# E as high and low products of the spread rows, behind the level-64 gram product

## The edit

For every build but the first, GpSimd splits gc and bp into an FP32R high part and the FP32R remainder, spreads each of the four for both sequences in one instruction, and TensorE forms E as the sum of two FP32R products with an FP32R copy of the block-diagonal matrix. The products move from before QK to behind the level-64 gram product (`join_y(2)`), ahead of KS. ScalarE's copies of E move behind the second tanh of the queries, ahead of the scaling of the gated rows.

```diff
 def broadcast_rows(b):
-    spread_done.wait(pe, build, 2 + b + 1)
+    spread_done.wait(pe, build, 2 + b + 1 if build == 0 else 4)
...
+    pe.wait_ge(block_kept, 1)
+    mm(bank, lhsT=block_r[:], rhs=spread_hi[:, b], start=True, stop=False)
+    mm(bank, lhsT=block_r[:], rhs=spread_lo[:, b], start=False, stop=True).then_inc(spread_ready.sem, 1)
...
                 if run:
                     turn_h(2, chain)
-                if run and build is not None:
-                    for b in range(B):
-                        broadcast_rows(b)
                 if run:
...                  QK of both sequences
                     join_y(2, chain)
+                    if build is not None:
+                        for b in range(B):
+                            broadcast_rows(b)
                     for b in range(B if stateful(chain) else 0):
...                  KS
 # ScalarE
                     tanh(qT[bp_][:, 0:2], 2, 2, build)
-                    for b in range(B):
-                        keep_coef(build, b)
                 if run:
                     copy_hn(2)
...
                     tanh(qT[bp_][:, 2:4], 4, 2, build)
+                    for b in range(B):
+                        keep_coef(build, b)
 # GpSimd
+def spread_gram(g, to):
+    tt(out=to[:, :, 0:BLK * BLK].rearrange("p b (t s) -> p b t s", t=BLK),
+       in0=g[:].unsqueeze(2).broadcast_to([P, B, BLK, BLK]),
+       in1=sel.unsqueeze(2).unsqueeze(1).broadcast_to([P, B, BLK, BLK]), op=ALU.mult).then_inc(spread_done.sem, 1)
...
+if run and build is not None:
+    gc_done.wait(pool, build, 2)
+    spread_ready.wait(pool, build - 1, 2)
+    nc.gpsimd.tensor_copy(gc_hi[:], gc[:]).then_inc(gc_split.sem, 1)
+    gc_split.wait(pool, build, 1)
+    tt(out=gc_lo[:], in0=gc[:], in1=gc_hi[:], op=ALU.subtract).then_inc(gc_split.sem, 1)
+    spread_gram(gc_hi, spread_hi)
+    gc_split.wait(pool, build, 2)
+    spread_gram(gc_lo, spread_lo)
...  the same for bp, with spread_beta
```

More of the change, by code:

```diff
@@ L117, in wait, with value @@
             eng.wait_ge(self.sem, v)
+class FromOne(Signal):
+    def value(self, step, k):
+        return super().value(step - 1, k)
 def group_start(step):
@@ L166, in build_program @@
         gbd = sb("gbd", B, P)
+        spread_hi, spread_lo = (sb(n, B, BLK * BLK + GRP * BLK, dtype=F32R) for n in ("spread_hi", "spread_lo"))
+        gc_hi, gc_lo = (sb(n, B, BLK, dtype=F32R) for n in ("gc_hi", "gc_lo"))
+        bp_hi, bp_lo = (sb(n, B, GRP, dtype=F32R) for n in ("bp_hi", "bp_lo"))
+        block_r = sb("block_r", P, dtype=F32R)
         state = sb("state", B, GRP * D)
@@ L312, in build_program @@
             sig("dmask_done", 2), sig("sk_done", 1), sig("spread_done", 4), sig("ttf_done", 2))
+        gc_split, bp_split, block_kept = FromOne(sem("gc_split"), 2), FromOne(sem("bp_split"), 2), sem("block_kept")
         sub_done, hx_done, sp_done, og_done, rs_done, on_done = (
@@ L639, in broadcast_rows @@
                         y_added.wait(pe, chain - 2, 1)
-                    mm(e_bank(build, b)[:, 0:spread.shape[2]], lhsT=blockdiag, rhs=spread[:, b], start=True, stop=True)\
-                        .then_inc(spread_ready.sem, 1)
+                    bank = e_bank(build, b)[:, 0:spread.shape[2]]
+                    if build == 0:
+                        mm(bank, lhsT=blockdiag, rhs=spread[:, b], start=True, stop=True).then_inc(spread_ready.sem, 1)
+                        return
+                    pe.wait_ge(block_kept, 1)
+                    mm(bank, lhsT=block_r[:], rhs=spread_hi[:, b], start=True, stop=False)
+                    mm(bank, lhsT=block_r[:], rhs=spread_lo[:, b], start=False, stop=True).then_inc(spread_ready.sem, 1)
                 def turn_kv(tile, i, signal):
@@ L1183, in _ @@
             act.wait_ge(ld_small, 16)
+            act.wait_ge(ld_cst, 16)
+            fn(block_r[:], blockdiag, ACT.Copy).then_inc(block_kept, 1)
             schedule(emit)
@@ L1603, in form_sub, with spread_beta @@
                        in1=nb.unsqueeze(3).broadcast_to([P, GRP, BLK // 2, n]), op=ALU.mult).then_inc(sub_done.sem, 1)
+                def spread_gram(g, to):
+                    tt(out=to[:, :, 0:BLK * BLK].rearrange("p b (t s) -> p b t s", t=BLK),
+                       in0=g[:].unsqueeze(2).broadcast_to([P, B, BLK, BLK]),
+                       in1=sel.unsqueeze(2).unsqueeze(1).broadcast_to([P, B, BLK, BLK]), op=ALU.mult).then_inc(spread_done.sem, 1)
+                def spread_beta(g, to):
+                    tt(out=to[:, :, BLK * BLK:].rearrange("p b (h t) -> p b h t", h=GRP),
+                       in0=g[:].unsqueeze(3).broadcast_to([P, B, GRP, BLK]),
+                       in1=sel.unsqueeze(1).unsqueeze(1).broadcast_to([P, B, GRP, BLK]), op=ALU.mult).then_inc(spread_done.sem, 1)
                 def mask_rows():
@@ L1622, in emit @@
                     inverse_sigma(chain - 2)
-                if build is not None:
+                if chain is None:
                     for b in range(B):
@@ L1635, in emit @@
                            in1=sel.unsqueeze(1).broadcast_to([P, GRP, BLK]), op=ALU.mult).then_inc(spread_done.sem, 1)
+                if run and build is not None:
[7 more added lines that the diff above has]
+                    spread_gram(gc_lo, spread_lo)
+                    bp_done.wait(pool, build, 1)
+                    nc.gpsimd.tensor_copy(bp_hi[:], bp[:]).then_inc(bp_split.sem, 1)
+                    bp_split.wait(pool, build, 1)
+                    tt(out=bp_lo[:], in0=bp[:], in1=bp_hi[:], op=ALU.subtract).then_inc(bp_split.sem, 1)
+                    spread_beta(bp_hi, spread_hi)
+                    bp_split.wait(pool, build, 2)
+                    spread_beta(bp_lo, spread_lo)
                 if run:
```

## The program it belongs to

```python
def step(Sstate, inp):
    q_t, k_t, v_t, a_t, b_t = inp
    Sstate = Sstate * a_t[..., None, None]
    v_pred = jnp.einsum('bhk,bhkv->bhv', k_t, Sstate)
    delta = (v_t - v_pred) * b_t[..., None]
    Sstate = Sstate + jnp.einsum('bhk,bhv->bhkv', k_t, delta)
    o_t = jnp.einsum('bhk,bhkv->bhv', q_t, Sstate)
    return (Sstate, o_t)
...
o = o * rsqrt(mean(o * o) + EPS) * out_norm_w * silu(x @ g_w.T)
x = layernorm(x + o @ o_w.T)
x = layernorm(x + ffn(x))
```

## The kernel as it stood

| what | value |
|---|---|
| median of three runs | 640.15 us (637.83 to 642.52) |
| profiled execution | 641.7 us, span 639.9 us |
| busy share of TensorE, VectorE, ScalarE, GpSimd | 90%, 83%, 69%, 48% |
| E's products on TensorE, FP32, 320 columns | 64 records, 433 ns median |
| spread of gc / of bp on GpSimd, one sequence | 620 / 291 ns median |
| products on GpSimd over 512 elements a partition (HT) | 1272 ns mean |
| ScalarE's waits for E | 4.0 us in 11 waits |
| VectorE's waits of PT for QK | 9.8 us in 32 waits |

### Profiler output for the unedited kernel

The page is one execution under the profiler, slowest core; times in us unless marked ns, Lnnn a source line. Parts: engine busy times, 40 slices in busy tenths (PEclk is TensorE's granted clock), DMA queues, the critical chain, the costliest instruction groups (busy, mean ns, idle before and its releaser), DMA issues.

```text
span 639.9 us, 15536 instructions
## 1 busy us (share of the span) xinstructions
PE 578.6 (90%) x5073; PEld 477.7 (75%) x5073; DVE 530.2 (83%) x2040; ACT 443.9 (69%) x1526; POOL 307.2 (48%) x376
## 2 busy tenths in 40 slices
PE   6568799999989999999899999998999896999995
PEld 6556677776867787768687877686778673999995
DVE  3987989898989899989798989898989986546554
ACT  3437688888776888887768888877688794552331
POOL 2535353836473638364736383647363623143332
PEclk9768999999999999999899999999999997999998
DMA  7332020001010101020111100010000040000000
GB/s 229 125 69 70 3 64 11 22 20 59 33 53 22 57 18 27 15 63 28 49 27 50 27 21 21 8 35 21 21 23 20 8 198 1 2 1 1 18 18 33
DMA packets 15536, 25.43 MB, mean 40 GB/s; under 512 B 4704, under 2 KB 9184, under 8 KB 15072
## 3 DMA queue, kind: packets, MB, share of 16 engines
q1 hardware_dynamic: 15456, 24.44, 13.0%
HBM read 21.75 MB, written 1.11 MB: 36 GB/s over the span
## 4 chain that ended last, share of the span: by engine, by line
issue 48%; POOL 30%; PE 17%; DVE 2%; ACT 1%; POOLq 1%; DMA 0%; SPq 0%; DVEq 0%; ACTq 0%
POOL sub L1602 8%; PE bank L827 6%; POOL gated L1678 4%; POOL rms L1584 3%; PE bank L843 3%; POOL DT L1612 3%; POOL spread L1628 3%; POOL kk L1660 2%; POOL HT L1642 2%; POOL sub L1650 2%; POOL spread L1633 1%; PE bank L505 1%; POOL wg_lo L1683 1%; PE bank L524 1%; PE bank L785 1%
## 5 line engine op out<-in xcount | busy, mean ns | idle before, releaser
L1269 DVE SCALAR_TENSOR_TENSOR conv<-bank,w_conv,conv 128x256 f32<-128x256 f32 x288 | 125.2, 478 | 15.0 <-ACT conv L887 13.3
L1667 POOL TENSOR_TENSOR HF<-zsub,cst 128x256 f32<-128x256 f32 x32 | 22.4, 721 | 156.9 <-DVE zsub L1311 156.9
L1307 DVE TENSOR_TENSOR zprod<-sub,zsub 128x20 f32<-128x20 f32 (+15 forms) x512 | 76.3, 191 | 0.0
L1311 DVE TENSOR_REDUCE zsub<-zprod 128x4 f32<-128x20 f32 (+15 forms) x512 | 74.8, 188 | 0.0
L887 ACT ACTIVATE conv<-bank,w_conv 128x256 f32<-128x256 f32 x96 | 44.5, 469 | 36.3 <-PE bank L505 28.9
L505 PE MATMUL bank<-xb_hi,w_hi 128*128 128x262 f32 x192 | 64.4, 335 | 5.8 <-ACT bank L1018 5.8
L524 PE MATMUL bank<-wo,OT 128*128 128x256 f32 x256 | 61.6, 385 | 0.0
L505 PE MATMUL bank<-xb_lo,w_hi 128*128 128x262 f32 x192 | 56.5, 294 | 0.0
L505 PE MATMUL bank<-xb_hi,w_lo 128*128 128x262 f32 x192 | 56.1, 292 | 0.0
L1642 POOL TENSOR_TENSOR HT<-HF,DT 128x512 f32<-128x512 f32 x32 | 40.1, 1272 | 30.8 <-ACT HF L1009 27.7
L1602 POOL TENSOR_TENSOR sub<-coef 128x256 f32<-128x256 f32 (+1 forms) x64 | 54.0, 863 | 0.0
(11 more groups left out here) (178 smaller groups left out, 1833.7 us busy)
## 6 DMA issues: line engine op xcount, KB each, us to landing
DT<-cum_rows SPq DMA_DIRECT2D x16, 512.0 KB, 4.9
w_raw<-wqkvT SPq DMA_DIRECT2D x3, 768.0 KB, 4.6
wg_raw<-wgT SPq DMA_DIRECT2D x4, 512.0 KB, 3.9
wo<-owT SPq DMA_DIRECT2D x4, 512.0 KB, 3.9
gx<-gram SPq DMA_DIRECT2D x16, 64.0 KB, 2.1
x_res<-xtok SPq DMA_DIRECT2D x2, 512.0 KB, 6.0
ff_all<-wgateT SPq DMA_DIRECT2D x1, 1024.0 KB, 4.7
ff_all<-wupT SPq DMA_DIRECT2D x1, 1024.0 KB, 6.8
```

The lines of the kernel that those rows point to most:

```text
L1269: stt(out=conv[:, m], in0=view[:, :, HALO - i:XW - i], scalar=w_conv[:, bj * TILES + m, TAPS - 1 - i:TAPS - i], in1=conv[:, m], op0=ALU.mu ...
L1307: tt(out=zprod[:, b, :, 0:t + 1], in0=sub[:, b, :, t, 0:t + 1], in1=zsub[:, b, :, 0:t + 1], op=ALU.mult).then_inc(z_prod.sem, 1)
L1311: nc.vector.tensor_reduce(zsub[:, b, :, t + 1], zprod[:, b, :, 0:t + 1], AX.X, ALU.add)\
```

## On the chip

New time over old: 1.0279, so slower.

The changed kernel takes 657.47 us (656.44 to 661.26, six runs) against 640.1 us of the kernel before on the same chips: a ratio of 1.0279, with a 95% interval of 1.0241 to 1.0316. It is slower by about 17 us. The profiled execution has a span of 654.7 us.

What follows compares the result with a forecast made beforehand. VectorE was taken to set the pace; about 0.6 us in some 11 steps, less some 0.3 us in four without KS, nothing in a group's last chunk, made 3 to 6 us slower: 643.5 us, range 635 to 651.

Steps and rivals of the forecast that it cites:

- the wait from which it was summed, VectorE's for the gate: VectorE wants the gate's tanh at 228.46, ScalarE ends it near 229.1: about 0.6 us wait in 11 or so steps.
- GpSimd's later work costs nothing: On GpSimd, sub's first half is ready near 219.6, before VectorE's substitution starts at 222.5; claimed cost: nothing.
- R as early as before: On VectorE, R still starts near 218.5: W2 comes about 0.45 us earlier, but E ahead of KS gives it back.
- ScalarE's delay: On ScalarE, the late copy of E delays the gated rows' scaling (218.0, not 216.29); about 1.1 us remain at the gate's tanh.
- The split's own work on GpSimd: GpSimd does about 2.3 us more per step, but the spread rows are in time; claimed cost: nothing.

## Afterwards

### Why the prediction was wrong

The forecast was 643.5 us, between 635 and 651, with the likeliest case a small loss. The kernel took 657.47 us, 1.0279 times the kernel before. That the forecast pointed to a loss at all was luck: the wait from which it was summed, VectorE's for the gate, did not come.

**The main cause.** E is the product that gives every partition its gram block, and times within a step are counted from VectorE's gram mask. Moving E behind the level-64 product makes ScalarE copy E about 3 us later in a step (at 9.71 us instead of 6.68). GpSimd forms sub, the coefficients of the substitution, about 2.3 us later; before, it was still busy with other work when the copy was made. Sub then lies on top of VectorE's silu of the queries and its first substitution products. These VectorE instructions and the GpSimd instructions read two operands from SBUF each, and they hold each other up. With the large sub products cut to one head of four, and E, its copies and the products behind it as late as in the changed kernel, the kernel took 644.28 us: about 13 of the 17 us are gone, and VectorE is busy 11.1 us less. With the split kept and E put back to its old place it took 635.49 us. With only a later start of sub added to the kernel before, it took 664.88 us, 23 us more than without it, and VectorE waited for sub only 1.6 us of that.

Three of the steps suffer in another way as well. They form w_lo, the low part of the next group's weights, on GpSimd between the two halves of sub. w_lo takes 3.45 us, moves with sub, and now lies on the silu, which it did not before.

**The step that failed: GpSimd's later work costs nothing.** The prediction asked only whether sub would be ready before VectorE needs it. That was answered rightly: sub starts late, but VectorE waits for no sub product in the changed kernel's waits. What was not asked is what VectorE runs meanwhile. The two silus went from 1.28 to 2.20 us in the first chunk of a head group (three of the four) and from 2.71 to 3.70 us in a step with w_lo, and the first substitution products from 0.23 to 1.1 us in both. The kernel before already showed the sign: its w_lo step has silus of 2.7 us, and its GpSimd square root (kk) takes 2.14 us beside the silu instead of 0.7.

The Trainium skill, "SBUF — State Buffer", section "Who interferes with whom", says that a VectorE instruction with two SBUF inputs contends with a GpSimd instruction that reads SBUF; by its section "Summary: rules for kernel authors" the one issued second is blocked until the first ends. The traces agree: the silu, bp (-beta/|k|^2) and zprod (the substitution products) grew (two SBUF inputs), while the reductions (one input, 74.8 us in all, before and after) and the taps (one operand in PSUM, 478 ns) did not. bp shows it most plainly. VectorE and GpSimd in the changed kernel:

```profile
213.71 0.84 DVE L1389 SCALAR_TENSOR_TENSOR bp<-beta,kk 128x8 f32<-128x8 f32 x1
214.48 0.99 DVE L1288 SCALAR_TENSOR_TENSOR conv<-bank,w_conv,conv 128x256 f32<-128x256 f32 x2
```

```profile
213.48 1.06 POOL L1627 TENSOR_TENSOR spread_lo<-gc_lo,cst 128x512 fp32r<-128x512 f32 x1
```

bp has eight elements a partition and ends at 214.55, as the spread does at 214.54. In a step with w_lo, products of R on VectorE, which read one operand from PSUM, run beside w_lo's 3.45 us and keep their 0.34 us each.

Two inputs are not the only case that the traces show. kk on VectorE, a TENSOR_SCALAR of two elements with one SBUF input, took 345 ns in the mean before, when it ran beside the spread of gc, and 204 ns after. One cast with one input, xb_hi, took 1.29 us beside sub in the changed kernel, where the others took about 0.43.

**R as early as before: missed by 0.3 us.** R is VectorE's first instruction on KS, the product of the state and the keys. The prediction let the product of queries and keys (QK) start 1 us sooner, the level-64 product come 0.45 us sooner, and E give this back ahead of KS in about 0.6 us. QK does start earlier, but the last level-64 product gained only 0.30 us (8.91 us into the step instead of 9.21), and from the start of E to KS it is 0.69 us. So KS starts 9.80 us into the step instead of 9.41, and R 10.86 instead of 10.58. With the split kept and E in its old place R starts at 10.27; against that, E ahead of KS costs 0.6 us in nine of the eleven steps with KS and under 0.1 us in the other two. All waits of R for KS together rose from 1.1 to 8.6 us. The kernel with sub cut to one head still takes 8.8 us more than the split alone. That is room for this and other effects of the place; how it divides stays open.

**ScalarE's delay: right in size, wrong in effect.** The scaling of the gated rows starts 10.36 us into the step instead of 8.41, 1.95 us later (1.7 was forecast), and the tanh of the gate ends at 21.16 instead of 20.15, 1.0 us later (1.1 forecast). But the 0.6 us wait charged in 11 steps did not come: VectorE's waits for the gate are 1.2 us in two cases, before and after. VectorE begins with the first of the two sequences, whose tanh ends at 20.68, and it takes it at 21.03, being 0.45 us later itself.

**The split's own work on GpSimd: free, as told.** The spread rows are ready in time, and bp's hold-up fits for the most part into gaps that were there: with the split alone bp takes 703 ns instead of 158, the taps' waits for ScalarE fall from 13.3 to 6.6 us, and the kernel gains 6 us. In a middle step of that run QK starts 6.52 us after the gram mask instead of 7.03.

### What to carry to other kernels

Before moving work of GpSimd in time, ask two questions and not one: is its result still ready when it is needed, and which VectorE instructions that read SBUF run beside it at the new time, those on two SBUF operands first. Ask it also of the work that follows in GpSimd's queue, as w_lo did here. A hold-up of this kind does not stand in VectorE's list of waits; compare the mean time of the same instructions in both traces, and the busy time of an engine whose instructions did not change. And judge a new form of an operation apart from its new place: here the form gained 6 us and the place lost over 20.

### What was not expected of the hardware

The hold-up goes both ways, and its length is set by the instruction that holds, not by the held one: bp, with eight elements a partition, was issued 0.23 us into a spread of 1.06 us and took 0.84 us instead of 0.16, to the end of that spread. And it is steep in time: in the kernel before with sub made late, sub started 0.35 us later in a middle step than in the changed kernel (10.57 instead of 10.22) and the silu 0.27 us sooner, and that brought a new loss of 0.86 us on the first substitution product.
